# Attention scores in strips of 32 queries of four heads, as one fp32 product each, computed behind the transposes and ahead of the next head's projection

**Profiler page.** How to read it: one execution, slowest core, us unless ns; L and a number is a source line. 1 busy time by engine, 2 the same in 40 slices (tenths; PEclk the granted TensorE clock), 3 DMA queues, 4 the chain that set the end, 5 groups by cost and what they waited for, 6 DMA issues and landing times.

```text
span 691.0 us, 11001 instructions
## 1 busy us (share of the span) xinstructions
PE 679.1 (98%) x3488; PEld 572.5 (83%) x3488; DVE 474.1 (69%) x1132; ACT 440.1 (64%) x1217; POOL 464.2 (67%) x453
## 2 busy tenths in 40 slices
PE   7999999899999999999999999999999999999998
PEld 6888888688888888888888888888888888888875
DVE  5687677677676767676767676767676767688752
ACT  3565578777676666676766666767686767664310
POOL 6576568395858676776767676768686858487510
PEclk9999999999999999999999999999999999999999
DMA  8488854412131312131212130313132330100012
GB/s 287 146 288 308 273 178 161 182 31 95 43 89 42 95 32 96 31 95 32 96 32 95 32 97 31 96 32 97 37 106 88 89 120 1 31 1 1 1 46 77
DMA packets 44025, 64.11 MB, mean 93 GB/s; under 512 B 3648, under 2 KB 24384, under 8 KB 43968
## 3 DMA queue, kind: packets, MB, share of 16 engines
q1 hardware_dynamic: 43968, 63.41, 27.9%
HBM read 43.47 MB, written 19.92 MB: 92 GB/s over the span
## 4 chain that ended last, share of the span: by engine, by line
PE 90%; DVE 3%; ACT 3%; issue 1%; POOL 1%; DMA 1%; SPq 0%; ACTq 0%; DVEq 0%; POOLq 0%
PE ob L427 9%; PE ob L428 9%; PE ob L429 9%; PE pj L429 8%; PE pj L427 8%; PE pj L428 8%; PE pv L427 5%; PE pv L429 4%; PE pv L428 4%; PE tl L517 4%; PE sc L428 3%; PE sc L427 3%; PE sc L429 3%; PE sc L502 2%; PE tu L427 1%
## 5 line engine op out<-in xcount | busy, mean ns | idle before, releaser
L735 ACT ACTIVATE probs<-probs,row_min 128x128 f32<-128x128 f32 x256 | 101.0, 395 | 81.4 <-DVE row_min L1097 81.4
L1055 DVE TENSOR_TENSOR pj<-pj,cos_sb 128x512 f32<-128x512 f32 x64 | 44.8, 700 | 124.5 <-ACT rope_sin L665 124.5
L886 POOL TENSOR_TENSOR rope_sin<-rope_sin,sin_sb 128x512 f32<-128x512 f32 x64 | 83.1, 1298 | 58.4 <-ACT rope_sin L665 58.2
L665 ACT ACTIVATE rope_sin<-pj 64x512 f32<-64x512 f32 x128 | 75.9, 593 | 68.7 <-PE pj L429 67.8
L901 POOL TENSOR_TENSOR pT<-pT,band_sb 128x512 fp32r<-128x512 f32 x48 | 62.6, 1304 | 80.5 <-ACT pT L665 73.3
L427 PE MATMUL pj<-xT_hi,wq_hi 128*128 128x512 f32 x256 | 103.9, 406 | 0.0
L429 PE MATMUL pj<-xT_hi,wq_lo 128*128 128x512 f32 x256 | 100.3, 392 | 0.0
L428 PE MATMUL pj<-xT_lo,wq_hi 128*128 128x512 f32 x256 | 99.9, 390 | 0.0
L427 PE MATMUL ob<-wo_hi,oT 128*128 128x512 f32 x192 | 75.9, 395 | 0.0
L428 PE MATMUL ob<-wo_lo,oT 128*128 128x512 f32 x192 | 75.4, 393 | 0.0
L429 PE MATMUL ob<-wo_hi,oT 128*128 128x512 f32 x192 | 74.7, 389 | 0.0
(11 more groups left out here) (244 smaller groups left out, 1903.2 us busy)
## 6 DMA issues: line engine op xcount, KB each, us to landing
keys<-oT SPq DMA_DIRECT2D x16, 512.0 KB, 2.7
raw<-in_wq SPq DMA_DIRECT2D x32, 256.0 KB, 2.7
k_sb<-keys SPq DMA_DIRECT2D x16, 512.0 KB, 3.5
v_sb<-values SPq DMA_DIRECT2D x32, 256.0 KB, 4.1
raw<-in_wo SPq DMA_DIRECT2D x32, 256.0 KB, 2.6
values<-pT SPq DMA_DIRECT2D x10, 512.0 KB, 4.4
values<-stage SPq DMA_DIRECT2D x6, 512.0 KB, 4.9
resid<-in_x SPq DMA_DIRECT2D x8, 256.0 KB, 4.8
```

Source lines behind the costliest of these rows:

```text
L665: return nc.scalar.activation(dst, src, ACT.Copy)
L735: last = nc.scalar.activation(e, e, ACT.Exp, bias=row_min[:, s % SMALL, i:i + 1], scale=-1.0, accum_out=row_sum[:, s % SMALL, i:i + 1])
L886: nc.gpsimd.tensor_tensor(rope_sin[:, :], rope_sin[:, :], sin_sb[:, :], ALU.mult).then_inc(q_scaled, 1)
L1055: TT(pj_bank[s % 2][:, :], pj_bank[s % 2][:, :], cos_sb[:, :], ALU.mult).then_inc(q_turned, 1)
```

**Starting point.**

| | before |
|---|---|
| time, median of 3 runs | 693.57 us (693.54 to 694.77) |
| the profiled execution's own time | 692.88 us |
| its span | 691.0 us |
| TensorE busy (PE) | 679.1 us, 98% |
| VectorE (DVE), ScalarE (ACT), GpSimd (POOL) busy | 474.1, 440.1, 464.2 us |
| 0 to 112 us: PE busy | 112.00 less 4.50 us |
| 112 to 160 us: PE busy | 45.02 of 48.00 us |
| 160 to 560 us: PE, DVE, ACT, POOL busy | 400.00, 276.82, 281.41, 292.02 us |
| 640 to 691 us: PE busy | 47.73 of 51.00 us |
| granted TensorE clock over the span | 0.997 |

**Task.**

```python
x = x + attention(layernorm(x)) @ wo
x = x + lora_mixture_ffn(layernorm(x))
# attention:
q, k = rope(x @ wq), rope(x @ wk);  v = x @ wv
scores = einsum('bqhgd,bshd->bhgqs', qg, k) * sm_scale
allowed = (j <= i) & (j > i - 128)
out = einsum('bhgqs,bshd->bqhgd', softmax(where(allowed, scores, neg)), v)
```

**Change tried.** Query vectors are no longer split into two parts. The four rotated heads of a unit are written interleaved, so that 128 columns hold 32 tokens of each of four heads (a strip). A step of the scores now takes one query block of a whole unit: four strips, each one fp32 product with 160 keys (128 in the first block of a sequence). The window inside a strip is cut by writing the last 32 columns over the first 32 where a mask says so, in PSUM; the minimum is taken and the exponentials are read from PSUM, and an exponential whose strip wraps is done in two pieces with two sums. Keys are no longer split, and the extra copy of the first block is gone. The scores of a block come three slots after its number, directly behind the transposes and ahead of the projection of the next head; the exponentials stand ahead of the swap of the next head on ScalarE. The order of the first loads, weights and items changes too, and with it some places in memory.

```diff
+STRIP = P // PER_GROUP
+STRIPS = SEQ // STRIP
+SEEN = P + STRIP
+LAG = 3
-IN_SLOTS = [[24, 25], [26, 27], [28, 29], [30, 31]]
+IN_SLOTS = [[24, 25], [26, 27], [28, 29], [30], [31]]
...
-            def scores(s):
-                u = unit_of(s)
-                k = k_sb[:, u % 2, :, :]
-                pe.wait_ge(q_lo_ready, s + 1)
-                pe.wait_ge(k_in[u % 2], 32 * (u // 2 + 1))
+            def scores(at):
+                u, i = divmod(at, QB)
+                pe.wait_ge(q_added, PER_GROUP * (u + 1))
+                pe.wait_ge(k_in[u % 2], 16 * (u // 2 + 1))
                 for p in range(2):
-                    wait(pe, scores_taken, 2 * s - 1 + p)
-                    for i in (2 * p, 2 * p + 1):
-                        if i == 0:
-                            nc.tensor.matmul(sc_bank[0][:, 0:P], q_first, k_first[:, u % 2, :],
-                                             start=True, stop=True)
-                            continue
-                        keys = slice((i - 1) * P, (i + 1) * P)
-                        mm = three(sc_bank[p][:, (i % 2) * 2 * P:(i % 2 + 1) * 2 * P], (q_hi[:, tok(i)], q_lo[:, tok(i)]),
-                                   (k[:, 0, keys], k[:, 1, keys]), True, True)
+                    wait(pe, exp_done, 2 * (at - 1) + p + 1)
+                    for k in range(2):
+                        m = 2 * p + k
+                        keys = slice(0, P) if i == 0 else slice((i - 1) * P + m * STRIP, i * P + (m + 1) * STRIP)
+                        mm = nc.tensor.matmul(sc_bank[p][:, k * 2 * P:k * 2 * P + (P if i == 0 else SEEN)],
+                                              q_place[u % 2][:, i * QB + m, :, :].rearrange("p h t -> p (h t)"),
+                                              k_sb[:, u % 2, keys], start=True, stop=True)
                     mm.then_inc(scores_done, 1)
...
# TensorE, one slot
-                if 4 <= s < SLOTS + 4 and s % QB:
-                    transpose_probs(s - 4)
+                if LAG < s <= SLOTS + LAG:
+                    transpose_probs(s - LAG - 1)
+                if LAG <= s < SLOTS + LAG:
+                    scores(s - LAG)
                 if s + 1 < SLOTS:
                     project_head(s + 1)
-                if 4 <= s < SLOTS + 4 and s % QB == 0:
-                    transpose_probs(s - 4)
-                if s < SLOTS:
-                    scores(s)
+                for n in items_at(TICKS + s):
+                    project_item(n)
...
# ScalarE
-            def q_split(s):
-                act.wait_ge(q_added, s + 1)
-                wait(act, scores_done, 2 * s)
-                copy(q_first, pj_bank[s % 2][:, 0:P])
-                copy(q_hi[:, :], pj_bank[s % 2][:, :]).then_inc(q_hi_ready, 1)
...
+            def exp_strip(at, m):
+                i = at % QB
+                src = sc_bank[m // 2][:, (m % 2) * 2 * P:(m % 2) * 2 * P + P]
+                dst = strip(at, m)
+                low = row_min[:, i, m:m + 1]
+                if i == 0 or m == 0:
+                    parts = [(dst, src)]
+                elif m == 2:
+                    parts = [(dst.rearrange("p (a n) -> p a n", a=2)[:, ::-1, :], src.rearrange("p (a n) -> p a n", a=2))]
+                else:
+                    parts = [(dst[:, m * STRIP:P], src[:, 0:P - m * STRIP]), (dst[:, 0:m * STRIP], src[:, P - m * STRIP:P])]
+                for n, (to, of) in enumerate(parts):
+                    last = nc.scalar.activation(to, of, ACT.Exp, bias=low, scale=-1.0, accum_out=row_sum[:, i, m, n:n + 1])
+                return last
...
# ScalarE, one slot
+                for at in weights_at(TICKS + s):
+                    weight_split(at)
...
+                if LAG <= s < SLOTS + LAG:
+                    exp_pair(s - LAG, 0)
+                    exp_pair(s - LAG, 1)
                 if s + 1 < SLOTS:
                     swap(s + 1)
...
-                if s < SLOTS:
-                    exp_pair(s, 0)
-                    exp_pair(s, 1)
-                if s + 1 < SLOTS:
-                    q_split(s + 1)
+                if LAG <= s < SLOTS + LAG:
+                    normalise(s - LAG)
...
# VectorE
             def q_add(s):
...
-                TT(pj_bank[s % 2][:, :], pj_bank[s % 2][:, :], rope_sin[:, :], ALU.add).then_inc(q_added, 1)
-
-            def q_low(s):
-                dve.wait_ge(q_hi_ready, s + 1)
-                TT(q_lo[:, :], pj_bank[s % 2][:, :], f32(q_hi[:, :]), ALU.subtract).then_inc(q_lo_ready, 1)
...
+                TT(q_place[u % 2][:, :, j, :], pj_bank[s % 2][:, :].rearrange("p (m t) -> p m t", m=STRIPS),
+                   rope_sin[:, :].rearrange("p (m t) -> p m t", m=STRIPS), ALU.add).then_inc(q_added, 1)
+
+            def merge(at, p):
+                dve.wait_ge(scores_done, 2 * at + p + 1)
+                both = sc_bank[p][:, :].rearrange("p (a n) -> p a n", a=2)
+                if at % QB == 0:
+                    TT(both[:, :, 0:P], both[:, :, 0:P], above[:, 2 * p:2 * p + 2, :], ALU.subtract)\
+                        .then_inc(strips_merged, 1)
...
+                    nc.vector.copy_predicated(both[:, :, 0:STRIP],
+                                              in_strip[:, :].bitcast(I32).unsqueeze(1).to_broadcast([P, 2, STRIP]),
+                                              both[:, :, P:SEEN]).then_inc(strips_merged, 1)
+                dve.wait_ge(strips_merged, 2 * at + p + 1)
+                nc.vector.tensor_reduce(row_min[:, at % QB, 2 * p:2 * p + 2], both[:, :, 0:P], AX.X, ALU.min)\
+                    .then_inc(row_min_ready, 1)
+
+            def inverse(at):
+                dve.wait_ge(exp_done, 2 * at + 2)
+                nc.vector.tensor_reduce(sums[:, at % QB, :], row_sum[:, at % QB, :, :], AX.X, ALU.add).then_inc(sums_ready, 1)
+                dve.wait_ge(sums_ready, at + 1)
+                nc.vector.reciprocal(inv_sum[:, at % QB, :], sums[:, at % QB, :]).then_inc(inv_ready, 1)
...
# VectorE, one slot
+                if LAG <= s < SLOTS + LAG:
+                    merge(s - LAG, 0)
+                    merge(s - LAG, 1)
+                if LAG <= s < SLOTS + LAG:
+                    inverse(s - LAG)
                 if s + 1 < SLOTS:
                     q_cos(s + 1)
...
-                if s < SLOTS:
-                    take_own(s, 0)
-                    take_before(s, 0)
-                    take_own(s, 1)
-                    lowest(s, 0)
-                    take_before(s, 1)
-                    lowest(s, 1)
...
# GpSimd, one slot
-                if 0 < s <= SLOTS:
-                    normalise(s - 1)
...
+                if LAG <= s < SLOTS + LAG:
+                    normalise(s - LAG)
                 if s + 1 < SLOTS:
                     q_scale(s + 1)
```

More of the change, by code:

```diff
@@ L59, in items_in_order @@
     for n in range(QB):
-        k, v = keys[QB * n:], values[QB + 3 * n:]
-        order += [k[0], k[1], v[0], k[2], v[1], k[3], v[2]] if n < QB - 1 else [k[0], k[1], v[0], k[2], k[3], v[1], v[2]]
+        order += keys[QB * n:QB * (n + 1)] + values[QB + n:QB + n + 1]
+    order += values[BLOCKS:]
     return order
@@ L154, in layer_kernel @@
         pT = sb("pT", [P, 2, 2, PER_GROUP * P], F32R)
+        with nc.sbuf_tensor("k_stage", [P, 4, SEQ], F32) as k_stage:
+            pass
         oT = sb("oT", [P, 2, 2, PER_GROUP * P], F32R)
@@ L180, in layer_kernel, with bank_of, strip, two_strips @@
         zT_hi, zT_lo, own_hi, own_lo = pT[:, 0, 0, :], pT[:, 0, 1, :], pT[:, 1, 0, :], pT[:, 1, 1, :]
[L181 to L186, removed]
-        lora_hT = rope_sin[:, :].rearrange("p (a b) -> p a b", a=QB)
[L189 to L195, removed]
+        k_rot, k_sin = rot[:, 0:2, :], rot[:, 2:4, :]
+        q_place = [q_even[:, :].rearrange("p (m h t) -> p m h t", m=STRIPS, h=PER_GROUP),
+                   rot[:, :, :].rearrange("p a (m h t) -> p (a m) h t", h=PER_GROUP, t=STRIP)]
+        after_heads = q_even[:, :].rearrange("p (a n) -> p a n", a=4)
+        y_place = [stage[:, 0, :], after_heads[:, 0, :], after_heads[:, 1, :]]
+        bb_sb = stage[:, 1, :]
+        bl_sb = after_heads[:, 2, :]
+        lora_rows = after_heads[:, 3, :]
+        lora_h = lora_rows.rearrange("p (a b) -> p a b", a=QB)
+        lora_hT = rope_sin[:, :].rearrange("p (a b) -> p a b", a=QB)
+        def bank_of(n):
+            return item_bank[n % 4 if n + 1 < len(ITEMS) else 1]
+        def strip(at, m):
+            return probs[:, at % QB, m, :]
+        def two_strips(at, m):
+            return probs[:, at % QB, m:m + 2, :]
         def wide_place(b):
@@ L259, in layer_kernel @@
         k_added = sem("k_added")
-        k_hi_ready = sem("k_hi_ready")
-        k_lo_ready = sem("k_lo_ready")
-        k_out = [sem(f"k_out{n}") for n in range(2)]
+        k_out = [sem(f"k_out{n}") for n in range(4)]
         v_out = [sem(f"v_out{n}") for n in range(VS)]
@@ L323, in f32, with from_strips, by_head @@
             return ap.bitcast(F32)
+        def from_strips(bank):
```

(183 more changed lines are left out.)

188 lines of the change are left out of this document (55 added, 133 removed).

**Effect.** The kernel now needs 2.6% less time.

| | before | after |
|---|---|---|
| time, median of 4 runs each on the same chip | 694.17 us (693.54 to 694.93) | 675.83 us (675.12 to 676.92) |
| ratio | | 0.9737, 95% interval 0.9718 to 0.9756 |
| span of the profiled execution | 691.0 us | 674.4 us |
| TensorE (PE) busy, idle | 679.06, 11.94 us | 661.10, 13.30 us |
| VectorE, ScalarE, GpSimd busy | 474.1, 440.1, 464.2 us | 398.3, 406.2, 461.2 us |

The kernel is 2.6% faster. The span of the profiled execution fell by 16.6 us: TensorE's busy time fell by 18.0, and its idle time grew by 1.4.

A forecast was written before the change was run, and what follows sets the result against it. The prediction took TensorE to bound the slots: 16 us saved on scores in 64 slots and 2 us early, less 4 us of stalls, gave 679 us, range 671 to 692.

The forecast's parts named there:

- the saving on TensorE: Scores of a slot on TensorE: 1.04 us in the mean instead of 1.29, saving 0.25 us a slot, 16 us in 64.
- the stalls: In some slots, TensorE waiting for the other engines; 4 us taken off the gain.
- the ring: Once a slot through ScalarE, GpSimd and VectorE, from one swap of the next head to the next: 8.3 us.
- The 8.35 us: Predicted length of a new slot, about 8.35 us, set next to 8.3 us of work on the other engines.
- Two terms: Four 512-wide VectorE steps at 0.68 us each, and six pieces of exponentials at about 2.4 us.
- the early part: New order of the first loads and of the early slots: may give 2 us.
- three waits of 2 us in the early slots: Before the change, TensorE waited 2 us three times in the early slots; part of what may give 2 us.

**Why the prediction was nearly right: the saving on TensorE was sized well, the stalls were put in the wrong place.**

The prediction said 679 us (671 to 692); the kernel took 675.83, down from 694.17 on the same chip.

**The main cause.** The change makes TensorE stream fewer columns for the scores, and TensorE bounds the slots. Before, a slot's scores were nine fp32r products of 256 columns and one fp32 product of 128: 1.29 us. After, they are four fp32 products of 160 or 128 columns: 1.09 or 0.89 us, 1.04 in the mean. TensorE was busy all of the 400 us from 160 to 560 us in both kernels, and its busy time over the span fell by 18.0 us, from 679.06 to 661.10. With 1.4 us more idle time that is the 16.6 us by which the span fell. The prediction had 0.25 us a slot and 16 us in all; four whole slots in the trace differ by 1.10 us, 0.275 each, or 17.6 us in 64. Where the last 0.02 us a slot comes from wasn't traced.

**Fewer products, or fewer columns?** In these traces an fp32 product of 137 columns costs 0.234 us and an fp32r product of 512 columns 0.228 us: per column 3.8 times as much, so one fp32 product costs as much as 3.8 fp32r products of its width, and replacing three by one loses at equal width. The Trainium skill, in "FP8 and Floating Point Precision", section "TensorE Precision Notes", says that true fp32 takes four passes through the array. The trace is close to that, with 3.8. With one fp32 product (of the upper parts) put into the kernel before in place of three, still with 256 columns of keys for a block of 128 queries, the scores took 1.52 us and the kernel 707.5 us against 694.1. So it is the strip of 32 queries of four heads, which needs 160 columns of keys instead of 256, that turns a loss of about 13 us into a gain.

**Relief of the other engines was not the cause.** The change also spared VectorE 76 us and ScalarE 34 us. With work put back at places where they stand idle (two minima over 512 columns on VectorE, three copies of 128 on ScalarE, in each slot), VectorE was busy 473 us and ScalarE 444, as before the change, and the kernel took 677.3 us, 1.5 us more than without that work: of the 18 us gained, nearly all stayed.

**The place of the scores.** The prediction used the new order only to build its ring; it did not price the place itself. With the scores put back behind the next head's projection and nothing else altered, the kernel took 706.3 us, 12 us more than the kernel before the change. There the chain transposes, projection, scores, merge, exponentials, swap, normalising and back to the transposes takes 8.68 us (8.62 in the mean of four slots), longer than TensorE's own 8.14 us in a slot. Ahead of the projection, the 2.7 us of projection run while the other engines work on the scores, and TensorE never waits for the normalised probabilities from 160 to 560 us. So the saving of columns is what is gained, and the place is what lets it be kept. The Trainium skill, in "Perfetto Trace Analysis", section "Identifying the Most-Contended Engine", warns that matmul busy time is a poor measure of how close a kernel is to its limit. The trace agrees: with the scores behind the projection TensorE shows 674.3 us busy for the same products that show 661.1 with the scores ahead, although it waits more. Slot lengths, from one start to the same start four slots on, did not mislead.

**The step that failed: stalls from the ring, 4 us.** The prediction saw a ring through ScalarE, GpSimd and VectorE that closes once a slot (swap of the next head, sine product, sum, residual, two lower parts, merge and minimum, exponentials, next swap), sized it at 8.3 us next to a slot of 8.35 and took off 4 us for stalls in the slots. The ring exists: two minima of together 1.19 us placed in it raised the time to 726.1 us, where the same two minima outside it, together with the three copies, cost 1.5 us. But without them it is 7.7 us long, 0.4 us less than the mean slot of 8.14, and from 160 to 560 us TensorE never waited for it: its table has no wait there, and in the slots looked at the transposes start 0.23 us after the product ahead of them, the pace of products without a wait. (The 8.35 us are right for a slot with six products with the values, but one slot in four has three and takes 7.70; a ring of 8.3 us would have cost more than the 4 us taken off.) Two terms were too big. VectorE's 512-wide steps in a row follow each other in 0.60 us, though their records are 0.68 us; and the six exponential pieces take 2.0 us, not 2.4, for pieces of 128, 96 and 32 columns cost 0.36, 0.31 and 0.26 us and not 0.40 each. Both paces stand in a timeline as the distance of starts; the mean length of a record does not give them.

**Early gain and late loss.** The prediction gave 2 us to the early part. More came, 3.7 us: the first head's projection starts 0.7 us sooner (68.74 us in place of 69.49), and two waits ahead of the products with the values, 1.62 and 1.36 us, are gone. Those two are all that TensorE waited in the early slots of the kernel before; the 2.1 us in its table of waits is the sum of the 1.36 and of a wait of 0.7 us near the end. So the prediction's three waits of 2 us in the early slots were two shorter ones. In the 0.7 us the clock may have a part, which wasn't separated from that of the new order of loads: in the kernel before, behind a wait of 2.2 us, the granted clock was 0.50 to 0.69 between 11 and 15 us, mostly the lower level of 1.2 GHz, and in the changed kernel, with no wait above 1.3 us there, it stayed at 1.00, 2.4 GHz. But behind the slots TensorE waits longer, 5.4 us from 560 to 640 us against 1.2 before. Of the waits of TensorE in the changed kernel, from its table of who waited for whom (total us, times, longest), these all fall behind 560 us:

```profile
PE tl L552 <- ACT probs L775: 2.4, 3, 1.6
PE pv L452 <- POOL pT L916: 1.4, 2, 0.7
...
PE ob L452 <- DVE oT L1094: 1.0, 1, 1.0
```

The longest, 1.64 us ahead of the transposes at 611 us, can be followed on VectorE:

```profile
605.18 0.69 DVE L1090 TENSOR_TENSOR pT<-tl,pT 128x512 fp32r<-128x512 f32 x1 [0.41 <-ACT pT L701]
605.79 0.91 DVE L1105 TENSOR_SCALAR q_even<-resid,moments,rstd 128x512 f32<-128x512 f32 x1
606.62 0.68 DVE L1110 TENSOR_TENSOR xT_lo<-pj,xT_hi 128x512 fp32r<-128x512 f32 x1
607.22 0.21 DVE L1075 COPY_PREDICATED sc<-in_strip,sc 128x64 f32<-128x64 int32 x1
...
611.12 0.64 PE L552 MATMUL tl<-eye_sb,probs 128*128 128x128 f32 x4 [1.64 <-ACT probs L775]
```

Three scores now fall into the tail, where no projection of a head covers them, and the second normalisation (L1105, L1110) stands for 1.43 us between the lower part and their merge, which so starts 2.04 us after the lower part and not 0.60 as in the slots. That is what the rows show for the 2.4 us ahead of the transposes; the other waits of the tail weren't followed, and another order for it was not tried.

Added up, the slots gave some 17.6 us and the early part 3.7, and more waiting of TensorE behind 560 us took 4.7: the 16.6 us of the span. The prediction had 16, 2 and a loss of 4, but put the loss in the slots. That a loss of its size came in the tail, where the prediction had none, is luck: without that loss the time would have been some 8 us from the forecast and not 3.

**What to carry to other kernels.**

Price a TensorE change in columns times passes, read from distances of starts, and look for a grouping of rows that needs fewer columns; a change from three reduced products to one full product loses unless the columns shrink too. When a product heads a chain through the other engines, put TensorE work that waits for nothing behind it, and add up the chain from one slot to the next: here the place alone was worth 30 us of time. To see whether another engine is about to become the bound, add a known piece of work to it once in its idle time and once in the suspected ring.

**What the runs showed of the hardware that was not expected.**

- An exponential with a sum costs by pieces more than by columns: pieces of 128, 96 and 32 columns followed each other on ScalarE in 0.36, 0.31 and 0.26 us, the read of the sum included.
- TensorE's busy time can hide waits: with the scores behind the projection it rose by 13 us with the same products. A product of 512 columns has a record of 0.39 us while the next starts 0.23 us after it, so where the next comes up to 0.16 us late, no idle time shows; and the four transposes read 0.66 us where they had waited, in place of 0.60.
